# Two clamps ahead of the rounding in an int8-style feed-forward of a decoder block

### What is the reference?

```python
def activation_quant(x):
    scale = 127.0 / jnp.clip(jnp.max(jnp.abs(x), axis=-1, keepdims=True), EPS, None)
    return jnp.clip(jnp.round(x * scale), -128.0, 127.0) / scale
def weight_quant(w):
    scale = 1.0 / jnp.clip(jnp.mean(jnp.abs(w)), EPS, None)
    return jnp.clip(jnp.round(w * scale), -1.0, 1.0) / scale
def bitlinear(x, w):                      # forward value
    return jnp.einsum('bsd,hd->bsh', activation_quant(x), weight_quant(w))
h = bitlinear(x, w1)                      # 512 -> 2048
h = gelu(h)
return bitlinear(h, w2)                   # 2048 -> 512
...
x = x + _L0_ffn_ref(_layernorm(x, axis=-1), L0_ffn_w1, L0_ffn_w2)
```

### What does the change do?

Where the scaled values were rounded in one VectorE instruction, there are now two. The first scales and takes the minimum with 127, the second takes the maximum with -128 and adds the rounding constant. This holds for the rows (hn) and for the hidden values (gl). Each of the two counts its semaphore up, the second waits for the first, and ScalarE waits for twice the count.

```diff
@@ dve_up, act_up
-            nc.vector.tensor_scalar(hn[:, :], hn[:, :], qs[:, 0:1], ROUND, ALU.mult, ALU.add).then_inc(x_step, 1)
+            nc.vector.tensor_scalar(hn[:, :], hn[:, :], qs[:, 0:1], QMAX, ALU.mult, ALU.min).then_inc(x_step, 1)
+            dve.wait_ge(x_step, 2 * t + 1)
+            nc.vector.tensor_scalar(hn[:, :], hn[:, :], -QMAX - 1.0, ROUND, ALU.max, ALU.add).then_inc(x_step, 1)
...
-            act.wait_ge(x_step, t + 1)
+            act.wait_ge(x_step, 2 * t + 2)
@@ ffn_period of ScalarE
-                        act.wait_ge(hq_step, t)
+                        act.wait_ge(hq_step, 2 * t)
@@ quantise_hidden
-                    nc.vector.tensor_scalar(gl[p], gl[p], qs[:, 1:2], ROUND, ALU.mult, ALU.add).then_inc(hq_step, 1)
+                    nc.vector.tensor_scalar(gl[p], gl[p], qs[:, 1:2], QMAX, ALU.mult, ALU.min).then_inc(hq_step, 1)
+                    dve.wait_ge(hq_step, 2 * t + 1)
+                    nc.vector.tensor_scalar(gl[p], gl[p], -QMAX - 1.0, ROUND, ALU.max, ALU.add).then_inc(hq_step, 1)
```

### What does the profiler show before the change?

The page is one execution under the profiler, slowest core; times in us unless marked ns, Lnnn a source line. Parts: engine busy times, 40 slices in busy tenths (PEclk is TensorE's granted clock), DMA queues, the critical chain, the costliest instruction groups (busy, mean ns, idle before and its releaser), DMA issues. The chain is left out here.

```text
span 791.7 us, 11414 instructions
## 1 busy us (share of the span) xinstructions
PE 678.5 (86%) x4148; PEld 559.9 (71%) x4148; DVE 574.5 (73%) x635; ACT 528.3 (67%) x1518; POOL 394.7 (50%) x259
## 2 busy tenths in 40 slices
PE   4998599899897997998996676787999799993996
PEld 4898498698696895985983444576969579571552
DVE  5549799699899899998998999532563255426673
ACT  1639989989989989999899774315112210234893
POOL 1417698598789798787987896010110011000000
PEclk9999899999999999999999579898999899998999
DMA  8740200200202002002014600383276431502001
GB/s 238 286 142 1 94 2 1 106 13 25 94 1 95 24 2 94 24 1 107 12 30 151 212 0 23 89 226 120 82 216 165 144 116 51 132 1 77 28 27 41
DMA packets 36410, 65.13 MB, mean 82 GB/s; under 512 B 19233, under 2 KB 20257, under 8 KB 34818
## 3 DMA queue, kind: packets, MB, share of 16 engines
q1 hardware_dynamic: 33410, 51.82, 20.5%
q0 software_dynamic: 2944, 12.58, 5.0%
HBM read 48.78 MB, written 11.42 MB: 76 GB/s over the span
## 5 line engine op out<-in xcount | busy, mean ns | idle before, releaser
L1023 POOL TENSOR_TENSOR h<-h,bc 128x896 f32<-128x896 f32 x126 | 263.3, 2089 | 91.6 <-DVE h L1426 63.2
L1139 ACT ACTIVATE dA<-dt,a_neg 128x111 f32<-128x111 f32 x1024 | 293.2, 376 | 16.9 <-DVE h L1426 16.7
L1426 DVE TENSOR_TENSOR_SCAN h<-dA,u 128x896 f32<-128x896 f32 x128 | 257.2, 2010 | 13.8 <-ACT dA L1139 13.8
L1271 PE MATMUL yb<-h,ident 128*128 128x224 f32 x636 | 151.3, 383 | 31.7 <-POOL h L1027 21.2
L1271 PEld LDWEIGHTS yb<-h,ident 128*128 128x128 f32 x636 | 124.1, 205 | 52.0 <-POOL h L1027 19.1
L1409 DVE TENSOR_TENSOR u<-u,bc 128x896 f32<-128x896 f32 x128 | 140.6, 1099 | 6.3 <-issue 2.0
L1205 PE MATMUL pre<-hT,w_in 128*128 128x112 f32 x960 | 113.1, 278 | 2.0 <-DMA w_in<-in_L_attn_W_in_dram 1.7
L1205 PEld LDWEIGHTS pre<-hT,w_in 128*128 128x128 f32 x960 | 112.8, 195 | 2.4 <-issue 1.8
L1027 POOL TENSOR_TENSOR h<-h 128x448 f32<-128x448 f32 x95 | 108.3, 1141 | 7.5
L324 POOL DMA_DIRECT2D t_dram<-tern x16 | 10.1, 629 | 134.6 <-DVE tern L454 134.6
L1282 PE MATMUL pre<-w_out,ym 128*112 128x512 f32 x128 | 60.1, 612 | 17.1 <-ACT dt L1116 15.7
(11 more groups left out here) (166 smaller groups left out, 854.5 us busy)
## 6 DMA issues: line engine op xcount, KB each, us to landing
bc<-bc_dram SPq DMA_DIRECT2D x8, 1792.0 KB, 6.5
raw<-in_L_ffn_w_dram POOLq DMA_DIRECT2D x8, 1024.0 KB, 14.2
kv<-in_ctx_dram SPq DMA_DIRECT2D x6, 750.0 KB
w_in<-in_L_attn_W_in_dram SPq DMA_DIRECT2D x8, 512.0 KB, 6.8
t_dram<-tern POOLq DMA_DIRECT2D x16, 256.0 KB, 2.4
w_out<-in_L_attn_W_out_dram SPq DMA_DIRECT2D x1, 2048.0 KB, 13.8
x_dram<-x SPq DMA_DIRECT2D x8, 224.0 KB, 2.2
w_in<-x_dram SPq DMA_DIRECT2D x1, 1792.0 KB, 12.2
```

What stands on the lines that cost most here:

```text
L1023: i = nc.gpsimd.tensor_tensor(states, states, of_states(bc[p], 1, k), ALU.mult)
L1139: i = nc.scalar.activation(dA[:, k % RA, (c * NU + n) * L + 1:(c * NU + n + 1) * L], dt[p][:, ct, 1:L], ACT.Exp, scale=a_neg[:, ct, state: ...
L1271: i = nc.tensor.matmul(yb[g % 2][:, 0:NC * L].rearrange("p (c t) -> p c t", c=NC), ident[:, :], h[:, k % RH, :, n, :], start=False, skip_g ...
L1426: nc.vector.tensor_tensor_scan(states, dA[:, k % RA, :], u[:, k % RU, 0:NC * NU * L], 0.0, ALU.mult, ALU.add).then_inc(scan_done, 1)
```

### How long did it take before?

| | |
|---|---|
| median of three runs | 793.55 us |
| the profiled execution's own time | 793.55 us |
| its span | 791.7 us |
| TensorE matmuls busy | 678.5 us (86%) |
| VectorE busy | 574.5 us (73%) |
| ScalarE busy | 528.3 us (67%) |
| GpSimd busy | 394.7 us (50%) |
| mean granted TensorE clock | 0.948 |

### What was expected?

VectorE was to become the feed-forward's limit, 0.67 us a tile beyond TensorE. Tile 2 0.48 us, tiles 4 to 6 3.1 us and the last hidden pass 1.28 us made 4.9 us: 798.5 us, range 797.0 to 800.5 us.

### Faster or slower?

Slower: a run takes 0.65% more time than it did.

The kernel after takes 798.99 us, the median of 21 runs (794.42 to 803.18), against 793.55 us for the kernel before (21 runs). The ratio is 1.0065 with a 95% interval of 1.0047 to 1.0085: 5.2 us slower, with 3.7 to 6.7 us as the interval. The profiled execution of after has a span of 797.8 us against 791.7 us. Each variant under Experiments with a ratio is compared with 24 further runs of the kernel before (median 794.43 us); one more, which took 1015.4 us at a granted clock of 0.649, is left out.

A forecast was written before the change was run, and what follows sets the result against it.

The forecast's parts named there:

- What a pass costs: Feed-forward, VectorE: new passes estimated at 0.44 us (hn) and 1.24 us (hidden values), 0.04 us handover each, 1.76 us a tile.
- Tiles 0 and 1 cost nothing: Two tiles quantised during the last attention period: their added passes fall in idle time and add nothing.
- The lone tile 2 costs 0.48 us: Feed-forward after the load: tile 2 stands alone on the chain, so its added rows pass costs 0.48 us.
- No slack ahead of tile 4, so the full 1.76 us again: TensorE takes tile 4's rows 0.25 us after ScalarE's conversion, read as plain handover, so tile 4 comes 1.76 us later again.
- VectorE becomes the limit at 8.70 us, 0.67 us a tile: Steady tiles: VectorE's chain grows from 6.94 to 8.70 us, 0.67 us beyond TensorE, charged for tiles 5 and 6 each.
- The last hidden pass counts in full, 1.28 us: Tail of the feed-forward: the last added hidden-value pass stands on the chain once more, 1.28 us.
- The clock: Risk without a size: longer gaps of TensorE may lower its clock, so the cost may be somewhat more.
- The strongest way to the other side: VectorE's idle time absorbs the steady passes; only first hn and last hidden pass count, 1.8 us, 795.3 us; within 0.5%: 0.13.

### Why was the prediction right, and where it was not?

The main cause is VectorE's added time in a stage where TensorE and VectorE wait for each other in turn, plus one added pass in the serial tail. Of 5.41 us that the feed-forward grew in the trace, 2.8 us lie in tiles 3 to 6, 1.3 us in the tail, 1.1 us in a last product at a lower TensorE clock, and 0.2 us ahead of tile 3. With the clamp on the rows alone those tiles grew by 0.3 us and the tail not at all; with the clamp on the hidden values alone, by 1.9 us and 1.3 us. The kernel took 798.99 us (ratio 1.0065, 1.0047 to 1.0085), and 798.5 us had been forecast. That it came so close is in part luck: 0.6 us too much up to tile 6 and 1.1 us of clock left out partly cancel. Without the clock term the stage grew by 4.3 us, which gives 797.9 us, inside the range too.

- **What a pass costs: right.** 1.24 and 0.44 us had been estimated, less than the passes they follow because both operands are constants, as in the passes that make the ternary weights; the rows show 1.23 and 0.43 us, and 0.04 us for each handover as estimated. The Trainium skill, "VectorE: DVE Perf Modes", section "The perf-mode tier table (the rule you actually need)", gives 1227 ns for such an operation on 2048 fp32 elements in SBUF; this trace agrees, with 1227 ns for the pass with two constants, and 1286 ns for the one that reads its scale from a tile.
- **Tiles 0 and 1 cost nothing: right.** VectorE still waits 3.19 us instead of 4.40 us for the last rows of the attention to be loaded.
- **The lone tile 2 costs 0.48 us: mis-sized.** The rows are done 0.5 us later, but TensorE's work behind them ran in part at the lower clock in both kernels (0.73 granted in after, 0.69 in before), and the first product took 4.20 us instead of 4.58 us; tile 3 starts 0.2 us later in the stage.
- **No slack ahead of tile 4, so the full 1.76 us again: wrong.** The 0.25 us between ScalarE's conversion and TensorE's turning in the kernel before were read as a handover. The handover is 0.05 us when it binds (in the kernel after, conversion done at 751.59 us, turning at 751.64 us). Besides, in the kernel before ScalarE had started that conversion 0.26 us after VectorE was done, behind the hidden values, and so there were 0.4 us of slack. Tile 4 comes 1.44 us later in the stage, not 2.2 us.
- **VectorE becomes the limit at 8.70 us, 0.67 us a tile: near in size, wrong as a mechanism.** The period grew by 0.78 us, from 8.03 to 8.81 us. VectorE was not the limit alone: over the four periods it is busy 30.66 of 35.23 us (87%) and waits for TensorE at every second output step, and TensorE, 32.83 us busy (93%), waits for it ahead of each of the tiles 4 to 6. The period is a loop: VectorE waits at an output step for TensorE's product, needs 8.67 us from there through the hidden values and the rows of a later tile, hands over in 0.71 us, and TensorE needs 8.21 us until the product that VectorE waits for next. Two tiles share this sum, which is 8.80 us a tile. With the clamp on the rows alone the loop gives 8.17 us and 8.18 were measured, though VectorE's own 7.4 us lie well under TensorE's 8.03; with the clamp on the hidden values alone it gives 8.56 us and 8.58 were measured. With all passes kept, but the hidden values quantised ahead of the output step, VectorE does not wait for TensorE in these tiles, and the four take 32.28 us instead of 34.92 (the whole kernel took 791.49 us; 2.7 us of what it gained on the kernel after are a last product at the full clock). The Trainium skill, "Perfetto Trace Analysis", section "Identifying the Most-Contended Engine", names the engine with the highest occupancy as the one to work on first, and for TensorE it goes by MFU (the share of the peak matmul rate) and the weight loads' busy share and not by matmul busy time. The weight loads are busy 16.96 of these 35.23 us (48%) and ScalarE 28.80 (82%), so VectorE with 87% comes first; this trace agrees in so far as VectorE's work did cost time. The size follows from the loop and not from the shares: each tile added 1.74 us to VectorE, and each pair of tiles, with 3.48 us added, grew by 1.56 us.
- **The last hidden pass counts in full, 1.28 us: right.** The tail up to ScalarE's last copy grew by 1.26 us, and by 1.26 us again in a kernel with a third hidden pass.
- **The clock: named as a risk, but left out of the sum.** The last product took 6.36 us instead of 5.23 us, at a granted clock of 0.57 instead of 0.69, and nearly the same in a second profile of each kernel. This left-out term of 1.1 us more than made up for the 0.6 us forecast too much up to tile 6 (3.6 us against 3.0).

The strongest way to the other side, VectorE's idle time taking in the steady passes, did not happen in this order of work. It nearly does where the hidden values are quantised ahead of the output step: tiles 3 to 6 are 0.2 us longer than before, though the tail is still 1.1 us longer.

What decides the clock of the last product stays open. It was 1.00 with the clamp on the rows alone, although TensorE's waits in the tail are about as long as in the kernel before (0.79 us in both ahead of the last turning, 1.74 and 1.75 us in its weight loads ahead of the product), and 1.00 in the other order. It was 0.68 with the clamp on the hidden values alone, although TensorE waits as long ahead of the last turning as in the kernel after (2.06 us), where it was 0.57. So the 1.1 us went with the kernel after in both of its profiles, but that the added passes cause them is not shown.

### What carries over to other kernels?

Where two engines wait for each other in turn, add up one round trip, with the handovers, and divide by the tiles that share it (two here); the busy shares of the engines do not give the period, and an engine with idle time may have less to give than it seems. Look at what its in-order queue waits for: work that is ready, moved ahead of that wait, can hide passes that cost time behind it, as long as the engine keeps its lead (here the order with both clamps gave back 2.6 of 2.8 us over four tiles). At the serial end of this pipeline the added pass counted in full.

### What did the runs show of the hardware?

TensorE's clock punishes added waits unevenly. In the kernel after, waits of up to 1.08 us between tiles left it at 1.00 over 742.26 to 777.49 us, while in the kernel with a third hidden pass waits of 2.33 and 2.47 us ahead of tiles 4 and 6 were each followed by a stretch at 0.73 that made the turning and the first product 1.6 us longer (6.4 us instead of 4.8). And the last product of this stage took 5.2 us before and 3.7 us with the clamp on the rows alone, after the same wait of 0.79 us ahead of the last turning; it took 6.4 us in the kernel after and 5.3 us with the clamp on the hidden values alone, after the same 2.06 us. The two profiles of before agree within 0.1 us, and so do those of after. So 1 to 3 us of difference between two variants can be the clock alone.
